# Moving the fetch of the output rows, the last unit's weights and the last denominator copy in an attention and projection kernel

### What does this kernel compute?

```python
x = x + xattn(layernorm(x), ctx_1024, ...)      # 64 keys per batch
h = layernorm(x)
s = sigmoid(h @ Ws)                             # a gate for each of 8 heads
vals, idx = top_k(s, 3)                         # other heads' gates are 0
scores = zeros_like(s).at[bi, ti, idx].set(vals)
q = (h @ Wq) per head;  k, v = (h @ Wkv) per head        # head width 64
attn = softmax((q * 64**-0.5) @ k.T)            # 1024 x 1024, 8 heads, 2 batches
out = attn @ v
proj = out @ Wo + bo
x = x + sum over heads of proj * scores
```

### What does the change do?

Three moves, with the same work and the same instructions:

- the fetch of `base0` is issued in the transfer program's turn for unit 14, behind the fetch of the projection's weights; that of `base1` in the turn for unit 15, behind a wait for the split of those weights. Both stood behind that loop.
- on ScalarE the copy of unit 15's denominators stands ahead of the copy of its raw outputs.
- on VectorE `weigh(U - 1)`, the reciprocal and the weights of unit 15, stands ahead of the wait for the fetched rows and of `finish_pair(0)`.

```diff
@@ transfers (sync)
                 if u + 2 < U:
                     for half in range(NH):
                         copy_k_hi(u + 2, half)
+                if u == U - 2:
+                    sp.wait_ge(base_stored, 16)
+                    sp.dma_start(base0[:, :, :], base_d[:, 0:NT, :]).then_inc(base_fetched, 16)
+                if u == U - 1:
+                    sp.wait_ge(wo_hi_done, 4)
+                    sp.wait_ge(wo_split, 4)
+                    sp.dma_start(base1, base_d[:, NT:G, :]).then_inc(base_fetched, 16)
                 if u + 1 < U:
                     set_max(u + 1)
...
                 if u:
                     spread(u - 1)
-            sp.wait_ge(base_stored, 16)
-            sp.dma_start(base0[:, :, :], base_d[:, 0:NT, :]).then_inc(base_fetched, 16)
-            sp.wait_ge(wo_hi_done, 4)
-            sp.wait_ge(wo_split, 4)
-            sp.dma_start(base1, base_d[:, NT:G, :]).then_inc(base_fetched, 16)
             weigh(U - 1)
             spread(U - 1)
@@ ScalarE
+            keep_den(U - 1)
             keep_o_raw(U - 1)
-            keep_den(U - 1)
             keep_o_hi(U - 1)
@@ VectorE
+            weigh(U - 1)
             dve.wait_ge(base_fetched, 32)
             finish_pair(0)
-            weigh(U - 1)
             finish_pair(1)
             finish_pair(2)
             scale_o(U - 1)
```

### What did one profiled run look like?

How to read it: one execution, slowest core, us unless ns; L and a number is a source line. 1 busy time by engine, 2 the same in 40 slices (tenths; PEclk the granted TensorE clock), 3 DMA queues, 4 the chain that set the end, 5 groups by cost and what they waited for, 6 DMA issues and landing times.

```text
span 420.4 us, 7530 instructions
## 1 busy us (share of the span) xinstructions
PE 409.6 (97%) x2862; PEld 259.2 (62%) x2862; DVE 293.5 (70%) x429; ACT 213.0 (51%) x303; POOL 302.4 (72%) x163
## 2 busy tenths in 40 slices
PE   7998999999999999999999999999999999999986
PEld 7886667756464747474646565565646474645686
DVE  4897658747585949494958677685959595958442
ACT  2358653646373737374747364554647373855200
POOL 2195311597999899979979998999899989793000
PEclk9999999999999999999999999999999999999999
DMA  8901433773142232314232324141423222510632
GB/s 276 294 20 27 125 96 100 249 239 96 43 131 66 87 100 72 102 51 103 81 98 61 109 71 129 29 144 29 125 47 106 75 78 53 126 28 2 227 134 94
DMA packets 32453, 43.35 MB, mean 103 GB/s; under 512 B 13753, under 2 KB 20386, under 8 KB 32034
## 3 DMA queue, kind: packets, MB, share of 16 engines
q1 hardware_dynamic: 30016, 37.96, 30.9%
q0 software_dynamic: 1152, 4.19, 3.3%
q10 hardware_dynamic: 1250, 0.72, 0.6%
HBM read 25.77 MB, written 8.57 MB: 82 GB/s over the span
## 4 chain that ended last, share of the span: by engine, by line
PE 80%; DVE 7%; DMA 6%; ACT 3%; issue 1%; SPq 1%; POOL 1%; ACTq 0%; DVEq 0%
PE psO L1418 25%; PE psS L1390 19%; PE psM L1240 6%; PE psS L1403 6%; PE psO L1240 5%; PE psM L1273 4%; PE psO L1273 3%; PE psS L1301 3%; DVE row_max L961 2%; PE psS L1435 2%; DMA wo_raw<-base_d 2%; PE psM L1168 2%; DMA bq_col<-in_L_xattn_bq_dram 2%; DVE acc L1081 1%; DMA max_rows<-max_turn 1%
## 5 line engine op out<-in xcount | busy, mean ns | idle before, releaser
L535 POOL TENSOR_TENSOR acc<-acc,prob 128x1024 f32<-128x1024 f32 x90 | 225.8, 2509 | 13.2 <-POOL acc L535 0.5
L765 ACT ACTIVATE prob<-psS 128x1024 f32<-128x1024 f32 x128 | 131.2, 1027 | 27.8 <-PE psS L1403 16.1
L1418 PE MATMUL psO<-prob,v_raw 128*64 128x512 f32 x512 | 113.6, 595 | 0.0
L961 DVE TENSOR_REDUCE row_max<-psM 128x2 f32<-128x1024 f32 x60 | 73.6, 1226 | 19.2 <-PE psM L1273 19.2
L1418 PEld LDWEIGHTS psO<-prob,v_raw 128*64 128x64 f32 x512 | 35.3, 137 | 70.2 <-issue 69.6
L961 DVE TENSOR_REDUCE row_max<-psO 128x2 f32<-128x1024 f32 x60 | 73.6, 1226 | 0.5 <-PE psO L1273 0.5
L1390 PE MATMUL psS<-qk_hi,k_hi 64*128 64x512 f32 x128 | 50.7, 396 | 0.2 <-ACT prob L765 0.2
L1390 PE MATMUL psS<-qk_hi 64*128 64x512 f32 x128 | 50.7, 396 | 0.2 <-ACT prob L765 0.2
L1390 PE MATMUL psS<-qk_lo,qk_hi 64*128 64x512 f32 x128 | 50.0, 391 | 0.0
L1390 PE MATMUL psS<-qk_lo,k_hi 64*128 64x512 f32 x128 | 50.0, 391 | 0.0
L1390 PE MATMUL psS<-qk_hi,qk_lo 64*128 64x512 f32 x128 | 50.0, 391 | 0.0
(11 more groups left out here) (196 smaller groups left out, 795.0 us busy)
## 6 DMA issues: line engine op xcount, KB each, us to landing
max_wide<-max_d SPq DMA_DIRECT2D x13, 512.0 KB, 3.8
k_hi<-qk_hi SPq DMA_DIRECT2D x32, 128.0 KB, 2.2
k_lo<-qk_lo SPq DMA_DIRECT2D x32, 128.0 KB, 2.3
v_d<-xnT POOLq DMA_DIRECT2D x8, 512.0 KB, 4.0
v_raw<-v_d SPq DMA_DIRECT2D x16, 256.0 KB, 3.3
wide<-weight_d SPq DMA_DIRECT2D x32, 128.0 KB, 2.9
x_sb<-in_x_dram SPq DMA_DIRECT2D x4, 512.0 KB, 8.0
xnT<-in_x_t_dram SPq DMA_DIRECT2D x2, 1024.0 KB, 10.9
```

The lines of the kernel that those rows point to most:

```text
L535: nc.gpsimd.tensor_tensor(acc[:, u % 2, :], *ins, ALU.add).then_inc(sum_done, 1)
L765: act.activation(prob[:, s % NPB, :], psS[:, s % 2, :], ACT.Exp, scale=SCALE).then_inc(exp_done, 1)
L961: dve.reduce_max(row_max[:, :, tile, half], max_bank(p)[:, :].rearrange("p (g k) -> p g k", g=NH), AX.X).then_inc(max_found, 1)
L1418: mm = pe.matmul(unit_half(psO, 0)[rows(half), :], v_raw[u % NS][:, t, :], unit_half(prob[:, (NT * u + t) % NPB, :], half), start=(t == 0) ...
```

### What were the times without the change?

| | before |
|---|---|
| time, median of 3 runs | 423.13 us (422.99 to 425.05) |
| time of the profiled execution | 422.18 us |
| its span | 420.4 us |
| TensorE matmul busy | 409.6 us (97%) |
| VectorE busy | 293.5 us (70%) |
| ScalarE busy | 213.0 us (51%) |
| GpSimd busy | 302.4 us (72%) |
| transfers, mean rate | 103 GB/s |

### What did the forecast say?

The prediction took TensorE to bound the kernel where the change acts, its projections setting the end. It took the whole 1.1 us stall off 423.13 us, giving 422.0 us, with a range of 421.2 to 423.1.

### What happened to the run time?

The kernel needs nearly the same time, 0.47% less.

| | before | after |
|---|---|---|
| time, median of 12 runs | 422.94 us | 421.17 us (420.64 to 422.06) |
| ratio after to before, 95% interval | | 0.9953 (0.9934 to 0.9972) |
| time of the profiled execution | 422.18 us | 420.92 us |
| its span | 420.4 us | 419.1 us |
| TensorE matmul busy | 409.6 us (97%) | 408.9 us (98%) |

The kernel is 1.8 us faster, 0.5%, with an interval of 1.2 to 2.8 us (0.0028 to 0.0066 of 422.94). The ratio is not the quotient of the two medians, which is 0.9958; the same holds for the ratios of the experiments. The two profiled executions differ by 1.26 us. The kernel of before has 12 runs now where it had three, and its median moved from 423.13 to 422.94 us.

The account below looks back on a forecast made before the run.

Parts of the forecast that it names:

- That TensorE sets the end, and the gain is at most its idle time: At the kernel's end: TensorE's projections, then one addition and one store, set the time; the gain is at most 1.1 us.
- The size of the stall, 1.1 us: TensorE idle for o_lo before going on at 407.35 us; without the wait it would go on at 406.25.
- That o_lo comes early enough: Last unit's remainder part: ready at about 404.7 us instead of 407.3, 1.5 us before TensorE wants it.
- the store of the weights would take what it took before: Last unit's weights: the store begins near 397.4 us, 2.6 us sooner; store and broadcast keep their lengths.
- Why the weights were late before: On VectorE the reciprocal stood behind the rows, landed at 398.8 us, and the first sums; weights stored only at 399.99.
- 1.7 us for the transfer of the denominators: Last unit's denominators, issued at 395.23 us, take about 1.7 us as a small transfer and land near 396.9.
- The other two moves: Of these, the earlier denominator copy on ScalarE was said to add only to o_lo's slack.
- That the early fetch harms nothing: First rows may hold up the row maxima issued at 367.19 us by a microsecond or two; expected to be absorbed.
- The slower ending: The 1 MB fetch delays those row maxima or unit 13's denominators, pushing unit 15 back about 2 us: 424.2 us.

### Why was the prediction right about what sets the time and too low in its gain?

The measured outcome, 422.94 us before and 421.17 after, in one sentence: the earlier fetch of the rows took away the one wait of TensorE in the projections, a stall of 1.37 us before the last head of the fifth pair of row tiles (pair 4), which needs o_lo, the remainder part of the last unit's outputs. From that pair's start to the last sum, "the stretch" below, the kernel before took 13.53 us and the kernel after 12.14.

- **That TensorE sets the end, and the gain is at most its idle time.** This held for the stretch. With nothing moved but TensorE's own order, so that it had other projections to do while the last weights were late, the stretch took 12.15 us and the kernel 421.57 us against 422.82: a ratio of 0.9967 (0.9935 to 0.9998). The chain of waits gave 7.55 us to the fetch of the rows, but hiding that wait needed no change to the fetch.
- **The size of the stall, 1.1 us.** The forecast took 1.1 us off the time before and called what was left the floor. This term was mis-sized, and it is the step that failed: it measured 1.37 us by TensorE's starts and 1.39 by the stretch. The 1.1 us is the wait as the view of waits counts it, from the end of the matmul group before, as if TensorE would have gone on at 406.25 us; its stream would have gone on at 406.09. From start to start of the matmuls, 405.97 to 407.35 and then to 407.58 where the stream steps by 0.12, the lost time is 1.26 + 0.11 = 1.37 us. The forecast of 422.0 us was too high by 0.8. Of that, 0.3 is this term. Another 0.2 is the median of before, which was 423.13 in three runs and 422.94 in twelve.
- **The rest.** The medians differ by 1.77 us, the stretch by 1.39. The interval of the ratio is 1.2 to 2.8 us and holds both. With the rows fetched early alone the medians differ by 1.48 us (422.82 to 421.34), and with the whole change save the denominators' earlier copy by 1.61 (421.21). Whether a few tenths of a microsecond are gained elsewhere stays open; in the traces nothing of the kind shows. By its ratio, 0.9945 (0.9913 to 0.9977), the early fetch alone gained 2.3 us, with an interval of 1.0 to 3.7 that holds the 1.39 as well. With 422.94 us and the 1.39 of the stretch the same sum gives 421.55 us; the measured median lies 0.4 below that, and 0.03 below the lower end of the range, 421.2.
- **That o_lo comes early enough.** It did, but with less slack than forecast: 0.9 us (405.34 against 406.21) instead of 1.5. The step that missed is that the store of the weights would take what it took before. It took 2.6 us instead of 1.7: issued at 397.03, it let the broadcast follow at 399.66, against 399.99 and 401.74 before. From there on all kept its length within 0.12 us: from the first issue of the broadcast to its use 3.61 us against 3.49, and from there to the end of o_lo 2.07 in both.
- **Why the weights were late before.** The prediction gave as the reason that the reciprocal stood behind the rows and the first sums on VectorE, and took 1.7 us for the transfer of the denominators. With VectorE's order changed alone (the weights ahead of the first sums, the fetch left where it was), that transfer took 3.6 us and ended at 399.92 us, just behind the last of the 2 MB of rows at 399.65; the stretch shrank by 0.43 us only and the kernel took 422.34 us, a ratio of 0.999 (0.9965 to 1.0016). For the kernel with all three moves the 1.7 us was right, since the rows had landed long before. The prediction does not name that as a condition, so on this point it was lucky. The trace before had shown the effect on another small transfer, the 4 KB of gates that the reciprocals are multiplied by, which took 7.3 us behind the rows. So the move of the fetch is what brings the time: alone it gave the stretch of 12.14 us and 421.34 us.
- **The other two moves.** On top of the early fetch they add slack, not time: 0.28 us to spare with the fetch moved alone, 0.59 with the weights' order too, 0.9 with the denominators' copy as well, each in one execution.
- **That the early fetch harms nothing.** Right. The first megabyte took 9.3 us, from 359.94 to 369.2, over the row maxima issued at 367.29, and TensorE's waits there stayed at 0.6 and 0.4 us. (The slower ending that the prediction priced, 2 us of delay on 422.0, adds up to 424.0 us and not to its 424.2; it did not occur.)

### What carries over to other kernels?

Price a stall of a busy engine from the starts of its instructions on both sides, against the step of its unbroken stream; the wait that a view lists can be shorter, here by 0.27 us of 1.37: 0.16 because overlapping instructions would have started before the end of the one ahead, 0.11 because the step behind the wait was longer too. Read the chain of waits for who released whom, but take the bound on a gain from the idle time of the engine that sets the end. A bulk transfer that nothing needs yet should not be issued just ahead of a small one on a chain: while the small one was held behind it, reordering its reader brought only 0.43 us of 1.39.

### What did the runs show of the hardware?

A 4 KB transfer issued 3.9 us behind a 1 MB one, from the same sequencer, ended just behind it: 3.6 us from issue instead of 1.7. One issued 0.4 us behind it took 7.3 us in the kernel before, and one 0.5 us behind it 5.1 in the kernel after, instead of 1.8 to 2.6. The Trainium skill, in the page "DMA: Bandwidth & Descriptors", section "Queues, rings and completion order", says that each of the 16 engines consumes its descriptors in ring order and that a semaphore increment lands only after every earlier write from that engine. By that rule the small transfer's signal must wait for what the bulk ahead of it still has on the engines that both use. The trace agrees: in the kernel before with the weights put ahead of the first sums on VectorE, and nothing else changed, the rows landed at 399.65 us and the denominators were there at 399.92. No run sent the small transfer from another sequencer, so the order within the queue and the load on the engines are not told apart as the cause.

A small store to DRAM is not of one length either. The 4 KB of weights took from 1.6 to 3.2 us over the 16 units of the kernel before and from 1.7 to 3.5 in the kernel after. The first 12 took 2.3 or more in both; the last four before, and all but the last of the last four after, took 1.6 or 1.7. The last one after took 2.6 us with no bulk transfer in flight (the rate between 397 and 399 us was 10 GB/s). A packet of 0.02 MB of instructions moved within that store, as it did in the changed kernel with the denominators' copy put back, where the store took 2.7 us. None moved within the last store of the kernel before and of the three other kernels, where it took 1.7. Whether that is the cause was not tried.
